# Key weights and half a chunk of context load first, the query bias becomes one column per group, GpSimd fills both key buffers

## The edit

The packed input puts the key weights and key bias first, and they get a load of their own ahead of x, the identity, the query bias and the mask; the first context chunk comes in two halves, three pieces are issued by ScalarE and five by SyncE. VectorE scales the key weights before it starts on x. The query bias is put into PSUM as one column per group, by two small matmuls in place of four wide ones, scaled by VectorE into `bq16`, and added to the queries by VectorE: for group 0 as the scalar operand of the two operations that were there, for groups 1 to 7 by a new operation in place in PSUM, on which ScalarE's `qlow` then waits; the scale of 16 goes into `xnT`. The constant rows of `kst` 0 move from VectorE to GpSimd; those of `kst` 1, which GpSimd filled at the start, are filled by it in four pieces after odd chunks 1 to 4. A step `q2` in `ORDER` marks where VectorE splits the queries of groups 1 to 7, and a unit waits for its context only where a piece begins.

```diff
@@ -66,4 +66,4 @@
 ORDER = [(x.rstrip("0123456789"), int(x.lstrip("kvmqx") or 0)) for x in (
-    "k0 k1 x k2 q0 k3 q1 k4 k5 k6 m0 k7 m1 k8 v0 m2 k9 m3 k10 v1 m4 k11 m5 k12 v2 m6 k13 m7 v3 "
-    "m8 v4 m9 v5 m10 v6 m11 v7 m12 v8 m13 v9 m14 m15").split()]
+    "k0 k1 x k2 q0 k3 q1 k4 q2 k5 k6 m0 k7 m1 k8 v0 m2 k9 m3 k10 v1 m4 k11 m5 k12 v2 m6 k13 m7 v3 m8 v4 "
+    "m9 v5 m10 v6 m11 v7 m12 v8 m13 v9 m14 m15").split()]
 UNITS = [x for x in ORDER if x[0] in "kv"]
@@ -74,2 +74,5 @@
     UNIT_BANK.append(min(allowed, key=lambda b: max([m for m in range(n) if UNIT_BANK[m] == b], default=-1)))
+
+CTX_PIECES = ((0, 1), (1, 2)) + tuple((u, u + 2) for u in range(2, U, 2))
+FILLS = (1, 2, 3, 4)
 WARM = 8
@@ -80,4 +83,3 @@
 
-A_COLS = dict(x=D, ident=P, bk=1, bq=GROUPS, maskq=4, wk=D, wv=D, wq=GROUPS * STK)
-A_FIRST = A_COLS["x"] + A_COLS["ident"] + 1 + GROUPS + 4
+A_COLS = dict(wk=D, bk=1, x=D, ident=P, bq=GROUPS, maskq=4, wv=D, wq=GROUPS * STK)
 B_COLS = dict(sel=2 * VW, vb=1, bo=D, lamq=2 * SUB, lamk=2 * SUB, wo=D, awq=D, awk=D, awv=D, awo=2 * D,
...
@@ -364,2 +370,4 @@
 
+        bias_ps = bank(0)[:, T:T + GROUPS]
+
         SPLITS = [(p, n, min(n + STAGE, total)) for p, total in enumerate((N1, N2)) for n in range(0, total, STAGE)]
@@ -691,3 +699,4 @@
         def load_context(engine, c):
-            engine.dma_start(ctxT[:, CK * c:CK * c + CK], ctx_in[:, CK * c:CK * c + CK]).then_inc(ctx_in_s[c], 16)
+            k0, k1 = UK * CTX_PIECES[c][0], UK * CTX_PIECES[c][1]
+            engine.dma_start(ctxT[:, k0:k1], ctx_in[:, k0:k1]).then_inc(ctx_in_s[c], 16)
 
@@ -705,6 +714,6 @@
 
-            A_WV, A_WQ = A_AT["wv"][0], A_AT["wq"][0]
-            for s0, s1, s in ((0, A_WV, a_in_s), (A_WQ, A_N, wq_in)):
+            A_X, A_WV, A_WQ = A_AT["x"][0], A_AT["wv"][0], A_AT["wq"][0]
+            for s0, s1, s in ((0, A_X, wk_in), (A_X, A_WV, a_in_s), (A_WQ, A_N, wq_in)):
                 sp.dma_start(wa[:, s0:s1], a_in[:, s0:s1]).then_inc(s, 16)
-            for c in range(2, CHUNKS):
+            for c in range(3, len(CTX_PIECES)):
                 load_context(sp, c)
@@ -719,3 +728,3 @@
                 stack_part(0, 1, CK * c, CK * c + CK, kparts, kst0_in[c])
-            sp.wait_ge(kst_set[1], 1)
+            sp.wait_ge(kst_set[1], len(FILLS))
             for n in range(2):
@@ -753,3 +762,3 @@
             nc.gpsimd.memset(negmax[:, :, :].rearrange("p a n -> p (a n)"), 0.0).then_inc(nm_zero, 1)
-            nc.gpsimd.memset(kst[:, 1, :].bitcast(F32), MPAIR).then_inc(kst_set[1], 1)
+            nc.gpsimd.memset(kst[:, 0, :].bitcast(F32), MPAIR).then_inc(kst_set[0], 1)
             pool.wait_ge(power_set, 1)
@@ -768,2 +777,5 @@
                                         ALU.subtract).then_inc(klo_odd, 1)
+                if n in FILLS:
+                    k = slice(S // len(FILLS) * FILLS.index(n), S // len(FILLS) * (FILLS.index(n) + 1))
+                    nc.gpsimd.memset(kst[:, 1, k].bitcast(F32), MPAIR).then_inc(kst_set[1], 1)
             pool.wait_ge(q_part, 1)
@@ -829,3 +841,3 @@
         def _(act):
-            for c in range(2):
+            for c in range(3):
                 load_context(act, c)
@@ -855,6 +867,6 @@
                 elif (kind, u) == ("q", 1):
-                    act.wait_ge(q_ps, 2)
-                    act.wait_ge(qmask, 3)
+                    act.wait_ge(q_biased, 1)
+                    act.wait_ge(qmask, 2)
                     nc.scalar.activation(qlow[:, 1:GROUPS, :], q_psum(1, GROUPS), ACT.Copy,
-                                         scale=mlow16[:, 0:1]).then_inc(q_low, 1)
+                                         scale=mlow[:, 0:1]).then_inc(q_low, 1)
 
@@ -903,6 +915,7 @@
             nc.vector.memset(warm[:, :].bitcast(F32), 0.0).then_inc(warm_set, 1)
-            nc.vector.memset(kst[:, 0, :].bitcast(F32), MPAIR).then_inc(kst_set[0], 1)
+            dve.wait_ge(wk_in, 16)
+            nc.vector.tensor_scalar(wk16[:, :], a_("wk"), SCALE_IN, None, ALU.mult).then_inc(wk_done, 1)
+            nc.vector.tensor_scalar(bk16[:, :], a_("bk"), SCALE_IN, None, ALU.mult).then_inc(wk_done, 1)
             dve.wait_ge(a_in_s, 16)
             nc.vector.bn_stats(stats[:, :], a_("x")[0:T, :]).then_inc(ln_s, 1)
-            nc.vector.tensor_scalar(bk16[:, :], a_("bk"), SCALE_IN, None, ALU.mult).then_inc(wk_done, 1)
             dve.wait_ge(ln_s, 1)
@@ -913,3 +926,2 @@
                                   by_rows(ident[:, 0:STK])).then_inc(pick_done, 1)
-            nc.vector.tensor_scalar(wk16[:, :], a_("wk"), SCALE_IN, None, ALU.mult).then_inc(wk_done, 1)
             by_sub = ident[:, ROW0:ROW0 + 2 * KROWS].rearrange("p (s a r) -> p a s r", s=2, a=2)
@@ -918,4 +930,4 @@
                                     ALU.add).then_inc(qmask, 1)
-            dve.wait_ge(qmask, 2)
-            nc.vector.tensor_scalar(mlow16[:, :], mlow[:, :], SCALE_IN, None, ALU.mult).then_inc(qmask, 1)
+            dve.wait_ge(bq_ps, 1)
+            nc.vector.tensor_scalar(bq16[:, :], bias_ps, SCALE_IN, None, ALU.mult).then_inc(bq_done, 1)
             dve.wait_ge(ln_s, 4)
@@ -925,4 +937,4 @@
             def split_queries(g0, g1, done):
-                nc.vector.scalar_tensor_tensor(out=qpart[:, g0:g1, :], in0=q_psum(g0, g1), scalar=SCALE_IN,
-                                               in1=qlow[:, g0:g1, :], op0=ALU.mult, op1=ALU.subtract).then_inc(done, 1)
+                nc.vector.tensor_tensor(qpart[:, g0:g1, :], q_psum(g0, g1), qlow[:, g0:g1, :],
+                                        ALU.subtract).then_inc(done, 1)
 
@@ -952,10 +964,12 @@
                     dve.wait_ge(xnT_ps, 1)
-                    nc.vector.tensor_copy(xnT[:, :], bank(1)[:, 0:T]).then_inc(xnT_done, 1)
+                    nc.vector.tensor_scalar(xnT[:, :], bank(1)[:, 0:T], SCALE_IN, None, ALU.mult).then_inc(xnT_done, 1)
                 elif (kind, u) == ("q", 0):
                     dve.wait_ge(q_ps, 1)
-                    dve.wait_ge(qmask, 3)
-                    nc.vector.tensor_scalar(qlow[:, 0:1, :], q_psum(0, 1), mlow16[:, 0:1], None,
-                                            ALU.mult).then_inc(q0_s, 1)
+                    dve.wait_ge(qmask, 2)
+                    dve.wait_ge(bq_done, 1)
+                    nc.vector.tensor_scalar(qlow[:, 0:1, :], q_psum(0, 1), bq16[:, 0:1], mlow[:, 0:1],
+                                            ALU.add, ALU.mult).then_inc(q0_s, 1)
                     dve.wait_ge(q0_s, 1)
-                    split_queries(0, 1, q0_s)
+                    nc.vector.scalar_tensor_tensor(out=qpart[:, 0:1, :], in0=q_psum(0, 1), scalar=bq16[:, 0:1],
+                                                   in1=qlow[:, 0:1, :], op0=ALU.add, op1=ALU.subtract).then_inc(q0_s, 1)
                     dve.wait_ge(q0_s, 2)
@@ -966,2 +980,7 @@
                 elif (kind, u) == ("q", 1):
+                    dve.wait_ge(q_ps, 2)
+                    nc.vector.tensor_tensor(q_psum(1, GROUPS), q_psum(1, GROUPS),
+                                            bq16[:, 1:GROUPS].unsqueeze(2).to_broadcast([P, GROUPS - 1, T]),
+                                            ALU.add).then_inc(q_biased, 1)
+                elif (kind, u) == ("q", 2):
                     dve.wait_ge(q_low, 1)
@@ -1002,3 +1021,4 @@
                 bank_read(pe, UNIT_BANK[i], i)
-                pe.wait_ge(ctx_in_s[u // 2], 16)
+                if u in [u0 for u0, _ in CTX_PIECES]:
+                    pe.wait_ge(ctx_in_s[[u0 for u0, _ in CTX_PIECES].index(u)], 16)
                 pe.matmul(bank(UNIT_BANK[i])[:, 0:UK], wk16[:, :], ctxT[:, UK * u:UK * u + UK],
@@ -1106,7 +1126,6 @@
             pe.wait_ge(pick_done, 1)
-            for g0, g1 in ((0, 1), (1, GROUPS)):
-                for s in range(2):
-                    pe.matmul(q_psum(g0, g1)[rows(s), :, :], pick[:, KROWS * s:KROWS * s + KROWS],
-                              a_("bq")[:, g0:g1].unsqueeze(2).to_broadcast([P, g1 - g0, T]),
-                              start=False, stop=False, skip_group_check=True)
+            for s in range(2):
+                last = pe.matmul(bias_ps[rows(s), :], pick[:, KROWS * s:KROWS * s + KROWS], a_("bq"),
+                                 start=False, stop=True, skip_group_check=True)
+            last.then_inc(bq_ps, 1)
             pe.wait_ge(wk_done, 2)
@@ -1124,3 +1143,3 @@
                     pe.transpose(bank(1)[:, 0:T], xn[:, :], ident[0:T, 0:T]).then_inc(xnT_ps, 1)
-                elif kind == "q":
+                elif kind == "q" and u < 2:
                     if u == 0:
@@ -1128,2 +1147,3 @@
                         pe.wait_ge(xnT_done, 1)
+                        pe.wait_ge(bq_done, 1)
                     else:
@@ -1131,3 +1151,3 @@
                     project_queries(*((0, 1), (1, GROUPS))[u])
-                else:
+                elif kind == "m":
                     pass1(u)
```

More of the change, by code:

```diff
@@ L123, in perceiver_layer @@
         mlow = sb("mlow", [P, 1])
-        mlow16 = sb("mlow16", [P, 1])
+        bq16 = sb("bq16", [P, GROUPS])
```

(6 more changed lines are left out.)

## The program it belongs to

```python
x = x + cross(layernorm(x), context)   # the stage that the change touches
x = x + self_attn(layernorm(x))
x = x + moe(layernorm(x))              # 8 experts, the best 2

def cross(x, c):                       # x 64x128, c 6272x128, 16 heads of 8
    q = x @ qw.T + qb; k = c @ kw.T + kb; v = c @ vw.T + vb
    q1, q2 = halves(q); k1, k2 = halves(k)        # 4 and 4 of each head
    a = softmax(q1 k1^T / 2) - lam * softmax(q2 k2^T / 2)
    return (a @ v) * 0.8 @ wo.T + bo
```

## The kernel as it stood

| | |
|---|---|
| median of 3 runs | 195.47 us (194.61 to 196.92) |
| profiled execution, its own time | 195.04 us |
| its span in the profile | 193.2 us |
| TensorE (PE) busy | 181.3 us (94%) |
| VectorE (DVE) busy | 145.7 us (75%) |
| ScalarE (ACT) busy | 135.2 us (70%) |
| GpSimd (POOL) busy | 86.0 us (44%) |
| granted TensorE clock | 1.00 of full speed |

### Profiler output for the unedited kernel

The page is one execution under the profiler, slowest core; times in us unless marked ns, Lnnn a source line. Parts: engine busy times, 40 slices in busy tenths (PEclk is TensorE's granted clock), DMA queues, the critical chain, the costliest instruction groups (busy, mean ns, idle before and its releaser), DMA issues.

```text
span 193.2 us, 5762 instructions
## 1 busy us (share of the span) xinstructions
PE 181.3 (94%) x2468; PEld 92.5 (48%) x2468; DVE 145.7 (75%) x202; ACT 135.2 (70%) x272; POOL 86.0 (44%) x80
## 2 busy tenths in 40 slices
PE   7999999989799999999999999999999998897993
PEld 2344567654244344444344344434344564553981
DVE  6468887978989999999999999999970100364473
ACT  3265544597759989989989989998999875031430
POOL 6366469100248998989999999000000000101000
PEclk9999999999999999999999999999999999999999
DMA  6962218896696335138127004000000200000000
GB/s 197 415 198 48 39 31 101 98 404 253 237 350 181 112 106 172 54 113 275 31 87 275 3 3 166 3 0 3 3 0 5 55 4 0 0 3 2 3 3 7
DMA packets 6073, 19.53 MB, mean 101 GB/s; under 512 B 1952, under 2 KB 2720, under 8 KB 5664
## 3 DMA queue, kind: packets, MB, share of 16 engines
q1 hardware_dynamic: 4528, 13.79, 24.3%
q0 software_dynamic: 1232, 4.46, 7.0%
q10 hardware_dynamic: 288, 0.92, 1.5%
HBM read 14.31 MB, written 3.25 MB: 91 GB/s over the span
## 4 chain that ended last, share of the span: by engine, by line
PE 71%; DMA 11%; issue 6%; SPq 4%; ACT 3%; DVE 2%; POOL 1%; POOLq 0%; DVEq 0%; ACTq 0%
PE acc L1089 25%; PE ring L1073 16%; PE p L1044 10%; DMA key_parts<-kparts 7%; PE ring L1004 6%; SPq L700 3%; ACT probs L873 2%; PE p L389 2%; DMA wa<-a_in 2%; PE p L411 2%; DMA kst<-key_parts 2%; PE ring L411 1%; PE ring L1060 1%; PE p L1004 1%; PE acc L411 1%
## 5 line engine op out<-in xcount | busy, mean ns | idle before, releaser
L932 DVE TENSOR_REDUCE mx<-p 128x2 f32<-128x896 f32 x112 | 117.8, 1088 | 5.4 <-PE p L1044 4.0
L873 ACT ACTIVATE probs<-ring 128x512 f32<-128x512 f32 (+1 forms) x208 | 107.6, 572 | 13.2 <-PE ring L1073 10.8
L1089 PE MATMUL acc<-probs,vall 128*18 128x256 f32 x768 | 59.8, 385 | 0.5 <-ACT probs L873 0.3
L1073 PE MATMUL ring<-qmax,kst 64*128 64x128 f16 x784 | 46.2, 219 | 1.5 <-ACT probs L873 0.4
L1073 PEld LDWEIGHTS ring<-qmax,kst 64*128 64x128 f16 x784 | 26.8, 94 | 41.7 <-ACT probs L873 27.5
L1044 PE MATMUL p<-kst,qraw 64*128 64x448 f16 x224 | 41.9, 352 | 1.5 <-DMA kst<-key_parts 1.0
L571 POOL TENSOR_TENSOR rstd<-veps,power 64x1 f32<-64x1 f32 x3 | 1.7, 557 | 57.3 <-DVE veps L579 55.2
L799 POOL TENSOR_SCALAR ctxT<-ctxT 128x1024 f32<-128x1024 f32 (+1 forms) x9 | 23.6, 2623 | 5.6 <-DMA ctxT<-w_in 5.0
L1089 PEld LDWEIGHTS acc<-probs,vall 128*18 128x18 f32 x768 | 13.3, 96 | 19.6 <-ACT probs L873 14.9
L1044 PEld LDWEIGHTS p<-kst,qraw 64*128 64x128 f16 x224 | 13.2, 94 | 8.3 <-issue 3.0
L791 POOL DMA_DIRECT2D ctxT<-w_in x9 | 5.6, 619 | 16.7 <-DMA key_parts<-kparts 14.6
(11 more groups left out here) (198 smaller groups left out, 169.2 us busy)
## 6 DMA issues: line engine op xcount, KB each, us to landing
kst<-key_parts SPq DMA_DIRECT2D x12, 392.0 KB, 3.8
ctxT<-w_in POOLq DMA_DIRECT2D x8, 512.0 KB, 4.6
ctxT<-ctx_in SPq DMA_DIRECT2D x5, 448.0 KB, 7.2
key_parts<-kparts SPq DMA_DIRECT2D x1, 1792.0 KB, 11.1
key_parts<-kparts SPq DMA_DIRECT2D x1, 1344.0 KB, 12.6
ctxT<-ctx_in ACTq DMA_DIRECT2D x2, 448.0 KB, 4.7
kst<-kparts SPq DMA_DIRECT2D x14, 56.0 KB, 2.2
wb<-b_in SPq DMA_DIRECT2D x1, 614.5 KB, 8.9
```

What stands on the lines that cost most here:

```text
L873: nc.scalar.activation(probs[:, q % PROBS, s, 0:n, :], ring[:, e % RING, 0:n * COLS].rearrange("p (i n) -> p i n", n=COLS), ACT.Exp, scale ...
L932: nc.vector.tensor_reduce(mx[:, g % 2, :, u], p1[:, n % 2, :, 0:UK], AX.X, ALU.max).then_inc(p1_empty, 1)
L1073: return pe.matmul(ring[:, entry(g, p, s) % RING, COLS * i:COLS * i + COLS], kst[tile(s), g % KBUF, P * t:P * t + P], qmax[tile(s), g % 2, :],
L1089: last = pe.matmul(sums_ps[row:row + 2 * VW, :, :], vall[:, t, g, :], probs[:, q % PROBS, :, i, :], start=(t < 4), stop=(t >= KT - 5), ski ...
```

## On the chip

Change in run time: +2.8%.

The change makes the kernel slower: 201.0 us (four executions, 199.79 to 202.71) against 196.19 us (four, 194.61 to 199.42), a ratio of 1.0279 with a 95% interval of 1.0159 to 1.0400.

The account below looks back on a forecast made before the run. VectorE's maxima were taken to set the pace from about 53 us, behind a chain from the first loads through the keys' DRAM round trip. 1.0 us saved less 0.3 us, about 0.7 us off 195.47 us, gave 194.7 us, range 193.2 to 196.3.

Parts of the forecast that it names:

- 0.7 us gained at the head: Start of the chain, first loads through key projections: 1.0 us saved less 0.3 us added, about 0.7 us off 195.47 us.
- The chain carries what the head saves to the end: From first loads through key projections, GpSimd's last low part and the keys' DRAM round trip: time saved arrives once, about 0.7 us.
- Fewer bias columns let the keys start 1.0 us earlier: Before the first key projection: four 448-column bias matmuls, 1.16 us, become a few of eight columns, 0.2 us; about 1.0 us saved.
- Loading the key weights first gains little by itself: First loads: x and the identity still land near 5.05 us, before the bias matmuls, so the new order alone gains little.
- The bias pass on VectorE makes ScalarE 0.3 us late: After group 0's queries: VectorE's bias pass takes about 0.63 us, so ScalarE reaches its 13.28 us key about 0.3 us late.
- The fills fit in GpSimd's idle time: Between key chunks: one key buffer's 2.73 us fill becomes four pieces of some 0.7 us, mostly in GpSimd's idle time.
- The strongest case against, 197.8 us: Fills delay the low parts 2.7 us and the bias pass another 0.6 us, against 1.0 us saved; slower by over 1%: 0.08.

## Afterwards

### Why the prediction was wrong

The forecast was 194.7 us: 0.7 us gained at the head, all of which reaches the end through the keys' way to DRAM and back. The measured time is 201.0 us, a ratio of 1.0279 (1.0159 to 1.0400), outside the range of 193.2 to 196.3 us.

The main cause is two losses that each trace shows in a different mix: the keys of group 2, the first that come back from DRAM, land up to 4 us later, and TensorE then works for some microseconds at half clock, behind its wait for these keys and again in the tail. In one trace of the changed kernel (201.12 us) the keys land 3.1 us later than before, some 2.2 us more are lost behind them at a clock of 0.50, and 0.7 us in the tail. In the other (199.79 us) the keys land on time, and the whole loss of 4.8 us falls in the group stage and the tail, where the clock dips to 0.50.

The new loads are enough to bring this on: the kernel before with them alone took 199.07 to 202.13 us in all six executions (ratio 1.0246, 1.0185 to 1.0307), and its trace has the keys land 8.16 us after their second issue, where the kernel before has 3.84 us, and TensorE wait 5.2 us for them instead of 1.0. They are not the only part that does it: with the bias alone changed eight of twelve executions took 199 us or more, with the fills alone three of twelve, and with no change five of 23.

- *The chain carries what the head saves to the end.* This is the step that failed. The prediction let a gain at the head pass through the keys' transfer back from DRAM as if that had a fixed length. In the traces it takes 3.8 to 8.2 us, depending on the execution. With the change the long executions are the rule: ten of twelve took 199 us or more, against nine of 23 of the kernel before beside it; of the six traces of 199.5 us or more, over all the kernels that were run, five have the keys land after 6.8 us or more. Even where the transfer took 4.12 us, in the trace of 199.79 us, only 0.1 us of the head's 0.4 us reached the landing.
- *The clock was left out.* The trace before has a clock of 1.00 throughout, and the prediction has no term for any other. That trace is not the rule: the kernel before, run ten more times, had mean clocks of 0.981 to 1.000. In the changed kernel's trace of 199.79 us the granted clock is 0.50 to 0.52 from 53 to 56 us, behind a wait of 1.3 us, and 0.50 from 168 to 171 us in the tail; the group stage loses 1.6 us and the tail 3.1 us, which is all of the 4.8 us by which that span is longer. With small matmuls in TensorE's idle time one execution of the changed kernel kept the full clock, and its span was 2.9 us shorter. The Trainium skill (TensorE: Matmul & The Clock Gate, section "HAM oscillation — how this bites in real kernels") describes a kernel that waits for a DMA between its blocks of matmuls, drops to the slower clock in these waits, and starts the next block slow. The stretch from 57 to 62 us with the loads alone agrees, at 0.50 behind 5.2 us of standing still. The length of a short wait doesn't settle it here: behind 1.3 us the clock fell in the trace of 199.79 us, and behind 1.2 us, in another trace of the kernel before, it stayed at 1.00.
- *Fewer bias columns let the keys start 1.0 us earlier.* Right in its mechanism: the bias matmuls take 0.23 us (0.2 forecast), and with the bias alone changed the first key starts at 5.82 us instead of 7.18 us, 1.36 us earlier; with the whole change it is 1.46 us.
- *Loading the key weights first gains little by itself.* Right on top of the bias, where it gains 0.1 us; by themselves the loads let the first key start at 6.35 us, 0.83 us earlier. But the price was missed: the query weights now come third on SyncE's queue instead of second, in the trace of 199.79 us GpSimd starts to copy them at 8.26 us instead of 6.76 us and is not free for its first low part before 10.25 us (10.36 us before), and TensorE's first scores come 0.40 us earlier, not 1.46 us. With the bias alone they come 0.97 us earlier. The last low part, made by GpSimd, ends at 28.15 us, 0.39 us earlier, where 0.7 us was forecast. Even that is not clear of the spread: in the five traces with the whole change it ends between 27.78 and 28.72 us, in the four with the old loads and the old bias between 28.29 and 28.54 us.
- *The bias pass on VectorE makes ScalarE 0.3 us late.* Wrong in its sign: the pass takes 0.62 us (0.63 forecast), but it starts early enough that ScalarE takes the high part that it took at 13.28 us already at 12.54 us, 0.74 us sooner.
- *The fills fit in GpSimd's idle time.* Nothing speaks against it: they take 0.75 us each, and the fills alone leave the time as it was (ratio 0.9976, 0.9927 to 1.0026).
- *The strongest case against, 197.8 us*, was built on the fills and the bias pass delaying the low parts, by 3.3 us in all. It had the side right by luck: the last low part was not later by more than 0.2 us in any trace with the change.

What was shown is that the loads are enough for the loss, and where it falls. What was not shown is the link between a load in the first 2 us and a transfer at 48 us. Contention with the loads of later weights, which are issued within 2.5 us of the keys' second transfer, is likely a part of it. With those held back until the keys had landed, the changed kernel's median fell from 201.24 to 198.32 us, and in the five traces where the keys land after 6.8 us or more, the first packets of GpSimd's loads come 1.4 to 1.5 us behind the first packets of the keys, in the five others with these loads 2.0 to 2.8 us behind. The Trainium skill (DMA: Bandwidth & Descriptors, section "Issuing engines are not separate DMA queues") says that transfers issued by different engines run on the same 16 DMA engines and interleave; that gain agrees with it. But with these loads held back the keys still took 5.34 us in the one trace, so this is not the whole of it.

### What to carry to other kernels

A wait that the trace shows as 1.0 us behind a DMA is one draw of a length that may vary by several microseconds: before a gain of 0.4 us is counted through it, look at several executions, and at the share of them in each group rather than at one profile. Where the critical chain leaves TensorE idle for a transfer, count the clock as well, in that stretch and in a tail of small dependent matmuls. When a load is put first, ask which load is now last on the queue and who waits for that one.

### What the runs showed of the hardware that was not expected

- Of two like transfers of 392 KB issued one behind the other, the second took 0.59 to 1.76 us to issue, the first 0.55 to 0.56 us in every trace; where the second took 1.0 us or more, the data landed 5.3 to 8.2 us after it, against 3.8 to 4.1 us in four of the five other traces.
- The same kernel's mean granted clock ran from 0.981 to 1.000 in ten executions of one core. In the tail it fell without a long wait: in the changed kernel's trace of 199.79 us it was at 0.50 from 166 us on, behind two microseconds in which TensorE was busy 1.22 us; in the trace of the kernel before it stayed at 1.00 behind three in which TensorE was busy 2.22 us, and through a tail with TensorE busy 12.29 of 15 us.
- GpSimd's weight loads were issued 0.26 to 0.27 us behind the keys' second transfer in ten traces, but their first packets moved 1.4 to 1.5 us behind the first packets of the keys in five of them, those where the keys landed after 6.8 us or more, and 2.0 to 2.8 us behind in the other five.
